# Scaling of x folded into the first two additions, x loaded in four pieces, and a reordered start

**Trace summary.** How to read it: one execution, slowest core, us unless ns; L and a number is a source line. 1 busy time by engine, 2 the same in 40 slices (tenths; PEclk the granted TensorE clock), 3 DMA queues, 4 the chain that set the end, 5 groups by cost and what they waited for, 6 DMA issues and landing times.

```text
span 858.7 us, 12552 instructions
## 1 busy us (share of the span) xinstructions
PE 832.9 (97%) x4338; PEld 703.5 (82%) x4338; DVE 459.2 (53%) x794; ACT 427.2 (50%) x1043; POOL 419.7 (49%) x301
## 2 busy tenths in 40 slices
PE   8999999999999999999999679999999999999997
PEld 6787888888888888888888568888888888888876
DVE  6865453424433583444334477676555655554674
ACT  5544453535445463534433456665666565544332
POOL 0185537162543536163423445765655555652465
PEclk9999999999999999999999879999999999999999
DMA  6555764636363544726266857855655565631011
GB/s 220 166 179 183 278 203 144 222 122 221 138 220 135 169 137 170 239 98 227 92 216 210 301 178 236 271 182 181 205 197 179 193 201 181 202 121 52 1 37 63
DMA packets 93135, 149.62 MB, mean 174 GB/s; under 512 B 7312, under 2 KB 44304, under 8 KB 93072
## 3 DMA queue, kind: packets, MB, share of 16 engines
q1 hardware_dynamic: 92784, 148.29, 51.0%
q10 hardware_dynamic: 288, 0.52, 0.2%
HBM read 96.36 MB, written 52.43 MB: 173 GB/s over the span
## 4 chain that ended last, share of the span: by engine, by line
PE 89%; DVE 5%; DMA 2%; issue 1%; ACT 1%; POOL 1%; SPq 0%; DVEq 0%; POOLq 0%; ACTq 0%
PE chain L1261 10%; PE chain L1263 10%; PE chain L1262 10%; PE extra L1261 8%; PE extra L1263 8%; PE extra L1262 8%; PE extra L1407 7%; PE extra L1413 6%; PE extra L1410 6%; PE chain L1393 6%; PE chain L1368 6%; PE extra L1380 3%; DMA acc<-in_x 1%; DMA w_raw<-in_w_v 1%; DVE w_lo L877 1%
## 5 line engine op out<-in xcount | busy, mean ns | idle before, releaser
L513 POOL TENSOR_TENSOR w_lo<-w_raw,w_hi 128x1024 fp32r<-128x1024 f32 x33 | 81.6, 2472 | 198.3 <-ACT w_hi L639 198.3
L749 ACT ACTIVATE probs<-probs,neg_max 128x128 f32<-128x128 f32 x256 | 99.4, 390 | 57.4 <-DVE neg_max L1086 57.4
L549 POOL TENSOR_TENSOR probs<-probs,prob_scale 128x512 f32<-128x512 f32 x64 | 66.9, 1046 | 85.5 <-DVE prob_scale L1095 85.1
L1407 PE MATMUL extra<-wo_hi,attn_hi 128*128 128x512 f32 x240 | 105.2, 438 | 2.8 <-DVE acc L1111 2.8
L1413 PE MATMUL extra<-wo_hi,attn_lo 128*128 128x512 f32 x240 | 101.8, 424 | 0.0
L1410 PE MATMUL extra<-wo_lo,attn_hi 128*128 128x512 f32 x240 | 101.7, 424 | 0.0
L639 ACT ACTIVATE w_hi<-w_raw 128x1024 fp32r<-128x1024 f32 x59 | 62.2, 1056 | 78.0 <-PE extra L1263 57.5
L541 POOL TENSOR_TENSOR full_bias<-mask_bias,pos_bias 128x1024 f32<-128x1024 f32 x32 | 76.4, 2389 | 50.1 <-DVE probs L1079 36.6
L1261 PE MATMUL chain<-t_hi,w_hi 128*128 128x512 f32 x256 | 100.0, 391 | 0.0
L1263 PE MATMUL chain<-t_hi,w_lo 128*128 128x512 f32 x256 | 99.6, 389 | 0.0
L1262 PE MATMUL chain<-t_lo,w_hi 128*128 128x512 f32 x256 | 99.6, 389 | 0.0
(11 more groups left out here) (154 smaller groups left out, 1847.1 us busy)
## 6 DMA issues: line engine op xcount, KB each, us to landing
kT<-k_scr SPq DMA_DIRECT2D x32, 512.0 KB, 3.8
qT<-q_scr SPq DMA_DIRECT2D x32, 512.0 KB, 4.7
v<-v_scr SPq DMA_DIRECT2D x32, 512.0 KB, 4.4
v_scr<-dve_out SPq DMA_DIRECT2D x48, 256.0 KB, 3.6
k_scr<-dve_out SPq DMA_DIRECT2D x48, 256.0 KB, 2.5
q_scr<-dve_out SPq DMA_DIRECT2D x48, 256.0 KB, 2.0
w_raw<-in_w_k SPq DMA_DIRECT2D x16, 512.0 KB, 4.7
w_raw<-in_w_q SPq DMA_DIRECT2D x16, 512.0 KB, 4.7
```

The costliest lines, as they stand in the source:

```text
L513: pool.tensor_tensor(w_lo[i][:, :], w_from[i][:, :], w_hi[i][:, :].bitcast(F32), ALU.subtract).then_inc(w_lo_made[i], 1)
L749: ins = act.activation(probs[p][:, b, :], probs[p][:, b, :], ACT.Exp, bias=neg_max[:, p, b:b + 1], scale=1.0, accum_out=sums[:, p, b:b + 1])
L1407: pe.matmul(bank, ah[:, at], wh, start=first, stop=False, skip_group_check=True)
```

**Starting point.**

| what | value |
|---|---|
| time, median of 3 runs (lowest, highest) | 860.68 us (859.33, 862.74) |
| the profiled execution's own time, and its span | 860.5 us, 858.7 us |
| TensorE matmuls (PE), busy | 832.9 us, 97% |
| VectorE (DVE), ScalarE (ACT), GpSimd (POOL), busy | 459.2, 427.2, 419.7 us |
| chain that ended last: PE, DVE, DMA | 89%, 5%, 2% |

**Computes.**

```python
n1 = layernorm(x)
q, k, v = rmsnorm(n1, ln_weight) @ w_q.T, ctx @ w_k.T, ctx @ w_v.T     # 32 heads of 128
p = softmax(where(mask, q @ k.T + position_bias, -inf))
x = x + tanh(g_xattn) * (n1 + (p @ v) @ w_out.T)
n2 = layernorm(x)
x = x + tanh(g_ffn) * (n2 @ W_base.T + b_base + experts_top2_of_8(n2))
```

**Patch.** It has four parts. The scalings in `begin_sum` are gone: the addition of turn 0 multiplies `acc` by `x_factor`, and the addition of turn 1 subtracts `x_shift`. x is loaded in four pieces of two tiles, three of them in group 11 ahead of its last stores and one in the loop's first pass. The first token loads go out on SyncE's queue between the first weight loads, not on ScalarE's, and the first step's products of two rounded halves are issued ahead of those that need a rest. In group 1, ScalarE rounds S_P2's weights after the copies into `kept_u`, not before.

```diff
             for c in range(2):
                 at = slice(c * BANK, (c + 1) * BANK)
                 sp.dma_start(w_raw[A11][:, at], w_v[0, A11, :, at]).then_inc(first_w_loaded[c], 16)
+                sp.dma_start(t_raw[B11][:, c, :], ctx[B11, :, c, :]).then_inc(first_t_loaded[c], 16)
...
+            def load_acc(i):
+                two = slice(2 * i, 2 * i + 2)
+                sp.dma_start(acc[:, two, :], x[two, :, :].rearrange("b p d -> p b d")).then_inc(acc_loaded[i], 16)
...
                         load_v(2)
+                        load_acc(0)
+                        load_acc(2)
+                        load_acc(1)
...
-            sp.dma_start(acc[:, :, :], x.rearrange("b p d -> p b d")).then_inc(acc_loaded, 16)
...
+                if h == 0:
+                    load_acc(3)
                 if h + 4 < H:
                     load_bias(h + 4)
...
-            for c in range(2):
-                act.dma_start(t_raw[B11][:, c, :], ctx[B11, :, c, :]).then_inc(first_t_loaded[c], 16)
             first_hi(0)
...
                 next_hi(g, S_P1)
-                next_hi(g, S_P2)
+                if g > 1:
+                    next_hi(g, S_P2)
                 next_hi(g, S_P5)
                 for t in range(PLACES):
                     keep_u2(g, t)
+                if g == 1:
+                    next_hi(g, S_P2)
...
             def add_out(n, t):
                 dve.wait_ge(out_projected, B * n + t + 1)
                 if n == 0:
-                    dve.wait_ge(acc_begun, t + 1)
+                    dve.wait_ge(h_made, 3)
+                    dve.wait_ge(acc_loaded[t // 2], 16)
+                    ins = dve.scalar_tensor_tensor(out=acc[:, t, :], in0=acc[:, t, :], scalar=x_factor[:, t:t + 1],
+                                                   in1=out_bank[t % 2][:, :], op0=ALU.mult, op1=ALU.add)
                 else:
                     dve.wait_ge(out_added, B * (n - 1) + t + 1)
-                dve.tensor_tensor(acc[:, t, :], out_bank[t % 2][:, :], acc[:, t, :], ALU.add).then_inc(out_added, 1)
+                    if n == 1:
+                        ins = dve.scalar_tensor_tensor(out=acc[:, t, :], in0=out_bank[t % 2][:, :],
+                                                       scalar=x_shift[:, t:t + 1], in1=acc[:, t, :],
+                                                       op0=ALU.subtract, op1=ALU.add)
+                    else:
+                        ins = dve.tensor_tensor(acc[:, t, :], out_bank[t % 2][:, :], acc[:, t, :], ALU.add)
+                ins.then_inc(out_added, 1)
...
-            def begin_sum(t):
-                dve.wait_ge(h_made, 3)
-                dve.wait_ge(acc_loaded, 16)
-                dve.tensor_scalar(acc[:, t, :], acc[:, t, :], x_factor[:, t:t + 1], x_shift[:, t:t + 1],
-                                  ALU.mult, ALU.subtract).then_inc(acc_begun, 1)
...
                 for n, t in after:
                     add_out(n, t)
-                if h < TURNS[0]:
-                    for t in range(HALF * h, HALF * (h + 1)):
-                        begin_sum(t)
...
                 for c in range(2):
+                    both = [operands(0, S_P1, t, c) for t in range(PLACES)]
+                    pe.wait_ge(first_w_hi, c + 1)
+                    pe.wait_ge(first_t_hi, c + 1)
+                    for t, ((lh, _), (rh, _)) in enumerate(both):
+                        pe.matmul(chain[t][:, :], lh, rh, start=c == 0, stop=False, skip_group_check=True)
                     pe.wait_ge(first_w_lo, c + 1)
                     pe.wait_ge(first_t_lo, c + 1)
-                    for t in range(PLACES):
-                        ins = three(chain[t][:, :], *operands(0, S_P1, t, c), start=c == 0, stop=c == 1)
+                    for t, ((lh, ll), (rh, rl)) in enumerate(both):
+                        pe.matmul(chain[t][:, :], lh, rl, start=False, stop=False, skip_group_check=True)
+                        ins = pe.matmul(chain[t][:, :], ll, rh, start=False, stop=c == 1, skip_group_check=True)
```

More of the change, by code:

```diff
@@ L210, in program @@
         piece_loaded = [sem(f"piece_loaded{p}") for p in range(2)]
-        mask_loaded, acc_loaded, ag_loaded, base_bias_loaded = (
-            sem(n) for n in ("mask_loaded", "acc_loaded", "ag_loaded", "base_bias_loaded"))
-        mask_made, bias_made, h_made, acc_begun = (sem(n) for n in ("mask_made", "bias_made", "h_made", "acc_begun"))
+        mask_loaded, ag_loaded, base_bias_loaded = (
+            sem(n) for n in ("mask_loaded", "ag_loaded", "base_bias_loaded"))
+        acc_loaded = [sem(f"acc_loaded{i}") for i in range(B // 2)]
+        mask_made, bias_made, h_made = (sem(n) for n in ("mask_made", "bias_made", "h_made"))
         scores_made, scores_biased, max_made = sem("scores_made"), sem("scores_biased"), sem("max_made")
```

**Effect.** Change in run time: -1.1%.

The changed kernel takes 850.89 us (median of 4 runs, 849.65 to 851.74), against 860.79 us before (4 runs). The ratio is 0.9892, with a 95% interval of 0.9876 to 0.9908: a gain of 9.9 us, or 1.08%. The forecast was 844.4 us with a range of 840.5 to 849.5 us, so the direction held and the range did not.

What follows compares the result with a forecast made beforehand. TensorE, busy for 97% of the span, was taken as the bound, so only its idle stretches could be won. Gains of 14 + 1.9 + 0.4 = 16.3 us gave 844.4 us, range 840.5 to 849.5.

Steps and rivals of the forecast that it cites:

- The main cause of the gain: Start of the head loop: TensorE's waits of 11.2 and 2.8 us, both caused by x's late load, should nearly go.
- what is left of the stall: Head 4's keys and queries land near 489.5 us, TensorE wants them near 486; about 4 us remain, low clock included.
- the start: First products: rounded ones begin about 0.9 us earlier, but VectorE and loads pace the next steps; 0.4 us gained.
- the 16.3 us forecast: Whole kernel: gain of 14 us in the head loop, 1.9 in the second group and 0.4 at the start.
- the worth of issuing x early: Before the head loop: three quarters of x issued about 3.5 us earlier, its first consumer two heads later.
- The low clock: After the head loop's two waits: matmuls lost some 2.3 and 1.75 us, counted as 4.0 us of the 18.0 us ceiling.
- Group 1: Second group: moving the w_hi conversion behind the copies into kept_u returns TensorE's 1.9 us.

**Why the prediction was right in direction and 6.5 us too low.**

**The main cause of the gain.** VectorE, which works in order, no longer stands still for x. Before, it waited 10.43 us for the 2 MB load and then scaled for 1.91 and 3.59 us, and TensorE waited 11.2 and 2.8 us behind it. After, no instruction waits for x, and TensorE's waits at the start of the head loop sum to 8.0 us in place of 14.0 us. This part of the prediction held. Either of these two parts of the change does it alone (the other two parts, in group 1 and at the start, stayed in each of these kernels): with x in one late load and only the additions folded the ratio to before was 0.9902 (0.9886 to 0.9919), with early pieces and the scalings kept it was 0.9892 (0.9875 to 0.9908), and with both it is 0.9892 (0.9876 to 0.9908). The two gains do not add: in each of the three kernels TensorE next waits for the queries of head 4.

**The step that failed: what is left of the stall.** The prediction named the next bound rightly, the keys and queries of head 4 behind x in a full queue, but priced what they leave at about 4 us, low clock included: they were to land near 489.5 us, with TensorE wanting them near 486. Both are taken here as times on the trace before, the only one there was. The changed kernel reaches this place 1.4 us sooner (the same tile of group 11's output is begun by VectorE at 469.74 us, against 471.12 us), so its times have to be moved by that much to be compared. TensorE stood ready at 484.7 us, which is 486.1 us on the trace before, as forecast. The queries landed at 492.6 us, which is 494.0 us there and 4.5 us later than forecast. From issue to landing they took 11.1 us, as long as before the change (11.2 us). The wait is 7.84 us, and behind it the clock reads 0.50 again. By the starts of the matmuls in the trace after, eight score matmuls and the eight that follow take 5.3 us instead of about 2.7 us there, so about 2.6 us more are lost (worked out). With the 0.2 us that the first addition is still waited for, 10.6 us remain, not 4. That term is about 6.6 us; the start, below, is 0.9 us. Together they make, to within 0.3 us, the 7.3 us by which the profiled gain, 9.0 us, fell short of the 16.3 us forecast. (By the medians the gain is 9.9 us and the shortfall 6.5.)

What was mis-sized is the worth of issuing x early. Three quarters of x were issued 5.3 us earlier (3.9 us relative to the work around them), and DMA was busier for it (its share from 474 to 492 us rose from 0.89 to 0.99), but the queries landed only 2.8 us earlier, and 1.4 us of that is the sooner start of everything there. With x again in one late load and the additions folded, TensorE waited 8.60 us for the queries: the early pieces take 0.8 us off the wait, no more. Nearly half of the wait is not x's at all: with the load of x left out, and x in the sum with it, 3.74 us of it remain, at a DMA share of 1.06 to 1.09. Each of these waits is read from one trace.

A new order does not give it back alone either. With all of x issued behind the keys and queries the wait for them fell to 2.08 us (the clock behind it still fell), but ScalarE's wait for the next piece of w_o, 5.29 us there and 5.52 us in the changed kernel, then came to bear: TensorE waited 2.70 us for the additions behind it. The ratio was 0.9878 (0.9861 to 0.9894), not told apart from the change. In this full stretch, moving one transfer forward uncovered the next one to wait for.

**The low clock.** Counting what the idling costs afterwards was right in kind. Before, the two slow stretches lost about 2.4 and 1.55 us by their matmuls' starts, after, the one loses 2.6 us. The prediction had most of 4 us coming back (of the 4 us that were to remain, the stall from 486 to 489.5 us leaves 0.5 us for the clock); 1.35 us did.

**Group 1.** In this group, the second, the rounding of weights that waited for a load was moved behind the copies into kept_u; predicted 1.9 us, and TensorE's 1.9 us wait there is gone, with none in its place between 60 and 75 us.

**The start.** Predicted 0.4 us gained, and the profiled execution lost about 0.5 us. The products of rounded halves began 1.4 us earlier (5.75 instead of 7.16 us), but the second step waited 1.26 us for its tokens, whose load is issued at 3.05 instead of 2.10 us, and the third sub-product (S_P5) began at 19.41 instead of 18.70 us. With the token loads back on ScalarE's queue, and the new order kept, S_P5 began at 17.64 us, against 18.42 to 18.81 us in three executions on the same chip with one queue. By these the new order of the products was worth about 1 us and the single queue cost about as much; but they are single executions that scatter by up to 1 us, so the two prices are estimates and not shown. The Trainium skill, page "DMA: Bandwidth & Descriptors", section "Issuing engines are not separate DMA queues", says that issuing from several engines only saves the issuing sequencer's time, usually small beside the transfer. The trace agrees as to what is saved, two issues of 0.42 and 0.43 us, against 7.6 us from issue to landing for the second step's tokens. Small as they are, those tokens were issued behind them, 0.95 us later than before, and the second step started when the tokens had come and been split.

**The account.** 6.0 us of waits in the loop, 1.35 us of low clock, and 1.4 us ahead of the loop (1.9 in group 1 less 0.5 at the start) make 8.75 of the 9.0 us between the two profiled spans. The rest is spread too thin to assign.

**What to carry to other kernels.**

When an engine that works in order is freed from a late transfer, look for the transfer that its consumer needs next, and price it by its issue-to-landing time in the saturated stretch (here 11 us), not by the median over the run (4.7 to 4.8 us). In the full stretch here, 2 MB fewer were worth 4.7 us; issuing most of them some 4 us earlier took 0.8 us off the wait, and a new order mainly moved the wait to the next transfer. The 0.8 us and the moved wait are read from single traces; moving bytes to a stretch that is really idle was not tried. Two parts of a change that remove the same wait do not add their gains.

**What the runs showed of the hardware that was not expected.**

- An issue itself can be held back: on SyncE's queue most issues of these loads take 0.4 to 0.6 us, but w_o's piece at 483.04 us took 5.95 us after the change, and 5.84 us before it, in both cases with DMA full (share 1.07). The transfer behind it in the list was issued only at 489.04 and 491.32 us. With x's load left out the same issue took 1.35 us and that of the next piece of w_o 3.20 us, with DMA full as well.
- An idle stretch of the same length did not always lower the clock. Before the change a wait of 2.80 us was followed by matmuls at 0.55. With x behind the keys a wait of 2.70 us was not: the stretch around it reads 1.00. In that same kernel a shorter wait, 2.08 us, was followed by matmuls at 0.57. With early pieces and the scalings kept, the matmuls after a wait of 3.54 us ran at full speed (1.13 us for eight), and those after the next 3.02 us at half (2.08 us). What TensorE did shortly before differs between these waits; the runs do not separate more than that.
- The first 20 us scatter by about 1 us between executions with the same start (S_P5 at 18.42 to 19.41 us), as much as the parts of the change that act there are worth.
